# A three-stage layer in one launch: a step-major copy of a scan's input, one mask moved to ScalarE, a constant first guess, and matmuls ahead of a proof

## The chip, the cores and the metric

The kernel runs on the 8 cores of one Trainium2 chip. Each core computes one of the 8 batch rows with the same program and exchanges nothing with the others. The metric is the device time of the slowest core, in microseconds (us). Five engines work side by side on a core, each through its own queue of instructions in order, and wait for each other by semaphores: TensorE (PE, its weight loads shown as PEld), VectorE (DVE), ScalarE (ACT), GpSimd (POOL) and SyncE (SP), which issues the transfers.

## The reference

A batch row is 512 tokens of 128 features. Four residual blocks follow one another:

```python
x = x + attention(layernorm(x))          # linear attention, 16 heads, depthwise convolution
x = x + moe(layernorm(x))                # 8 experts, the best 2 of each token, silu gate, hidden size 256
x = x + spiking(layernorm(x))            # below
x = x + moe(layernorm(x))                # the same experts once more
```

The spiking block works along the 512 tokens as time. Its neuron is

```python
def lif_step(v, x_t):
    v = v + (x_t - v) * 0.5
    s = (v - 1.0 >= 0)
    v = v * (1.0 - s)                    # a spike resets the state
    return v, s
```

```python
R, K, V = x @ Wr.T, x @ Wk.T, x @ Wv.T   # each goes through lif_step: r, k, v
h = h * 0.9 + k * v;  y = r * h
x1 = layernorm(x + y @ Wo.T) * g1 + b1
s1 = lif_scan(x1 @ W1.T + b1f)           # 512 features ("ffn")
out = lif_scan(s1 @ W2.T + b2f)          # 128 features ("out")
return layernorm(x1 + out) * g2 + b2
```

## The kernel before

The tokens are worked on in two halves, A (0 to 255) and B (256 to 511). The two mixtures of experts give four units, A1, B1 (first) and A2, B2 (second). A unit runs 8 experts, each of two chunks: `up(u, e, c)` on PE, silu on ScalarE, `gate_product` on DVE, then `down(u, e)` on PE one expert later. In B1 and A2 ScalarE weighs the experts' outputs (`weigh`) and PE adds them up (`add`); in A1 and B2 DVE weighs them. `route` on DVE finds each token's two best experts and writes their weights (`comb`), for which every weighing waits. What else has to happen beside a unit is written into its queue by hand: a dictionary says after which expert and chunk, for instance `(4, 1): ffn_out(B)` behind chunk 1 of expert 4. `keep_warm(n)` puts n matmuls without use (bf16, 512 columns) into PE's queue.

**The recurrences.** A neuron's state is a recurrence over time. The kernel keeps u, the state before the reset; then u_t = keep_(t-1) * u_(t-1) + x_t / 2, with keep = 0.5 where u < 1 and 0 where it spiked. DVE's scan instruction computes it if keep is known. So it is guessed first. `segments` cuts a half into segments of 16 steps (8 for the first half of rkv), runs all segments abreast, one step at a time, two DVE instructions a step (`warm_u` or `u` from seg_v and the input, L1139; `seg_v`, the reset state, L1149), and starts each segment early, `WARM_F` = 26 steps for the ffn layer, from zero. The guess is then checked: keep is written from it (`keep_of`, L1169), the scan runs over the half (`scan`, L1175), and its spikes are compared with the guessed ones (`mismatch`). PE sums the mismatches with a column of ones into side2 (L454), ScalarE reads the sum into SBUF (`read_count`, L703), and each engine that needs it loads it into a register. If it is over 0, GpSimd computes the half step by step (`prove_behind`), and `proved` is signalled in either case.

- `ffn_segments` (A, B) reads `f_in`, [128, 4 chunks of features, 26 + 512], one time step of all segments at once: 4 x 16 elements, 16 floats apart. u of the ffn layer lies in `experts_f` in the profile's rows. Its first instruction (a copy, L1143) waits for the four fills of ScalarE (`ffn_fill`, L742).
- `running` holds recurrences that DVE advances by `meanwhile()` between instructions that depend on each other. While half A is checked, ffn_b is running; in A2 three steps of it follow each gate product.
- `ffn_spikes(h)` writes the guessed spikes, for which `ffn_out(h)` on PE waits. `ffn_check(h)` writes f_keep in four instructions on DVE, scans four times and compares.
- `out_check(h)` has no segments. Its guess is d_in itself: keep from d_in, a scan, keep from that scan's result, a second scan, and the comparison.
- On PE half A then runs: `count_ffn`, 9 warmers, `count_out`, `redo_out` (loads the count; runs lif2 again if it is over 0), 3 warmers, `g_tokens` (waits for `proved`; x1 + out for the last layernorm, into side0), 20 warmers, `features(A2)`. DVE's `g_stats` waits for `g_ps`, which the last matmul of `g_tokens` signals.
- For half B, `count_ffn`, `ffn_out`, `count_out`, `redo_out` and `g_tokens` stand beside experts 4 to 6 of A2, and DVE's `ffn_check(B)`, `out_check(B)`, `g_stats(B)` behind chunk 1 of expert 3, expert 4 and expert 6.
- After A2 PE runs `keep_warm(6)` and then `features(B2)`, the transposes with which B2 starts.

```python
for j in tiles:
    ins = v.max_index(best_no[:, j], best[:, j], scores[:, j])
st.did(ins)
st.settle()
st.did(v.tensor_copy(part(best_nof, u.half), part(best_no, u.half)[:, :, 0:TOP]))
st.settle()
```

## Time and profile before

| | |
|---|---|
| median of 3 runs | 207.75 us (207.37 to 208.19) |
| the profiled execution | 207.05 us, of which the span from first to last instruction is 205.2 us |
| spans of the 8 cores | 203.0 to 205.2 us |
| PE, DVE, ScalarE, GpSimd busy | 77%, 75%, 30%, 15% of the span |
| mean granted TensorE clock | 0.908 to 0.929 on the 8 cores |

Times in the rows are us from the start of the span of the slowest core. A matmul's row shows its whole latency, so neighbours overlap; where the text speaks of PE's time for one, it is the distance from start to start. DVE and ScalarE rows overlap a little for the same reason.

### The profile page before, as it was taken

Reading aid. Unit: us, or ns where it says so; the run is one execution under the profiler, and the core shown is the slowest. Engines: PE = TensorE matmul, PEld = TensorE weight load, DVE = VectorE, ACT = ScalarE, POOL = GpSimd, SP = SyncE. Lnnn points to the kernel's source line nnn. Section 1 sums busy time; section 2 is a strip of 40 time slices with the busy share of each in tenths; the row PEclk is TensorE's granted clock in tenths of the full one; section 3 lists DMA queues with packets and bytes.
Section 4 is the critical chain, followed back from the end, with each engine's and each line's share of the span. In section 5 each row is a group of like instructions: output and inputs, shape, how many; then the busy total and the mean of one; then the engine's idle time right before and its main releaser. Section 6 shows DMA issues by size and latency. Waiting matters only on the chain.

```text
span 205.2 us, 3181 instructions; the slowest of 8 cores (203.0 to 205.2 us)
## 1 busy us (share of the span) xinstructions
PE 158.1 (77%) x1004; PEld 124.2 (61%) x1010; DVE 153.4 (75%) x629; ACT 60.6 (30%) x168; POOL 31.5 (15%) x64
## 2 busy tenths in 40 slices
PE   7679969999999997755003973559678979889992
PEld 2359449999999983433001642215478959578991
DVE  2273465866769998988999989997898994547662
ACT  4174103422364541314000060000324344243320
POOL 3236966000200003040000110002200000200000
PEclk9997696999999999999655698588999999999999
DMA  5897000000000000000000000000000000000000
GB/s 99 220 358 256 6 0 0 2 3 0 2 3 0 2 3 0 0 3 0 0 0 0 2 0 3 0 0 0 0 2 3 2 0 5 0 26 0 5 0 26
DMA packets 2818, 5.27 MB, mean 26 GB/s; under 512 B 368, under 2 KB 1648, under 8 KB 2672
## 3 DMA queue, kind: packets, MB, share of 16 engines
q1 hardware_dynamic: 2800, 5.06, 8.3%
q8 instruction: 8, 0.13, 0.3%
q14 instruction: 10, 0.08, 0.1%
HBM read 4.80 MB, written 0.26 MB: 25 GB/s over the span
## 4 chain that ended last, share of the span: by engine, by line
DVE 44%; PE 43%; issue 6%; ACT 2%; POOL 2%; DMA 1%; DVEq 0%; ACTq 0%
PE down_bank L392 11%; DVE seg_v L1149 10%; DVE warm_u L1139 6%; PE down_bank L304 4%; DVE experts_f L1139 3%; PE up_a L292 3%; PE up_b L292 3%; PE up_b L294 3%; PE up_b L293 3%; PE up_a L293 3%; PE up_a L294 3%; PE side L404 2%; DVE hidden L1083 2%; DVE rkv_u L1139 2%; DVE experts_f L1175 2%
## 5 line engine op out<-in xcount | busy, mean ns | idle before, releaser
L304 PE MATMUL down_bank<-warmer 128*128 128x512 bf16 x114 | 35.4, 450 | 3.2 <-ACT wrong_sink L703 1.4
L392 PE MATMUL down_bank<-down_w,hidden 128*128 128x128 f32 x256 | 34.4, 277 | 3.1 <-DVE acc L1098 1.4
L392 PEld LDWEIGHTS down_bank<-down_w,hidden 128*128 128x128 f32 x256 | 31.3, 191 | 4.4 <-issue 3.9
L304 PEld LDWEIGHTS down_bank<-warmer 128*128 128x128 bf16 x119 | 12.9, 113 | 17.6 <-issue 9.3
L1149 DVE SCALAR_TENSOR_TENSOR seg_v<-warm_u 128x64 f32<-128x64 f32 (+2 forms) x106 | 21.4, 214 | 1.2
L454 PE MATMUL side<-mismatch,ones_b 128*1 128x256 bf16 x16 | 3.4, 331 | 22.1 <-DVE mismatch L1206 17.7
L643 ACT ACTIVATE silu<-up_a 128x256 f32<-128x256 f32 x32 | 12.3, 383 | 27.1 <-PE up_a L294 22.5
L292 PE MATMUL up_a<-x_hi,experts_lo 128*128 128x256 f32 x56 | 19.1, 340 | 0.9 <-DVE hidden L1083 0.8
L1083 DVE TENSOR_TENSOR hidden<-silu,up_a 128x256 f32<-128x256 f32 x32 | 13.4, 417 | 7.3 <-ACT silu L643 7.3
L292 PE MATMUL up_b<-x_hi,experts_lo 128*128 128x256 f32 x64 | 18.5, 289 | 0.2 <-DVE hidden L1083 0.2
L293 PE MATMUL up_b<-x_hi,experts_hi 128*128 128x256 f32 x64 | 18.3, 286 | 0.0
L294 PE MATMUL up_b<-x_lo,experts_hi 128*128 128x256 f32 x64 | 18.3, 286 | 0.0
L1083 DVE TENSOR_TENSOR hidden<-silu,up_b 128x256 f32<-128x256 f32 x32 | 13.4, 419 | 4.6 <-ACT silu L643 3.7
L454 PEld LDWEIGHTS side<-mismatch,ones_b 128*1 128x1 bf16 x16 | 1.1, 90 | 25.1 <-DVE mismatch L1206 19.5
L293 PE MATMUL up_a<-x_hi,experts_hi 128*128 128x256 f32 x56 | 16.0, 285 | 0.0
L294 PE MATMUL up_a<-x_lo,experts_hi 128*128 128x256 f32 x56 | 15.9, 285 | 0.0
L643 ACT ACTIVATE silu<-up_b 128x256 f32<-128x256 f32 x32 | 12.3, 384 | 9.7 <-PE up_b L294 9.6
L1139 DVE SCALAR_TENSOR_TENSOR warm_u<-seg_v,f_in 128x64 f32<-128x64 f32 x50 | 13.1, 262 | 0.7
L672 ACT ACTIVATE weighted<-down_bank,comb 128x128 f32<-128x128 f32 x30 | 9.4, 364 | 14.0 <-PE down_bank L392 12.1
L292 PEld LDWEIGHTS up_b<-x_hi,experts_lo 128*128 128x128 f32 x64 | 12.5, 196 | 0.4 <-DVE hidden L1083 0.4
L293 PEld LDWEIGHTS up_b<-x_hi,experts_hi 128*128 128x128 f32 x64 | 12.5, 196 | 0.0
L294 PEld LDWEIGHTS up_b<-x_lo,experts_hi 128*128 128x128 f32 x64 | 12.5, 195 | 0.0
(213 smaller groups left out, 309.2 us busy)
## 6 DMA issues: line engine op xcount, KB each, us to landing
experts_f<-in_experts SPq DMA_DIRECT2D x4, 512.0 KB, 10.1
down_w<-in_down SPq DMA_DIRECT2D x1, 1024.0 KB, 12.5
x_tok<-in_x SPq DMA_DIRECT2D x1, 256.0 KB, 2.9
attn_w<-in_attn_w SPq DMA_DIRECT2D x1, 256.0 KB, 4.9
rkvo_w<-in_rkvo SPq DMA_DIRECT2D x1, 256.0 KB, 10.7
lif_w<-in_lif_w SPq DMA_DIRECT2D x1, 256.0 KB, 11.2
lif_f<-in_lif_w SPq DMA_DIRECT2D x1, 256.0 KB, 12.4
out_x<-moe_out SPq DMA_DIRECT2D x2, 128.0 KB, 1.9
```

The lines of the kernel that those rows point to most:

```text
L292: mm(out, w_lo, m_hi, start=True, stop=False)
L293: mm(out, w_hi, m_hi, start=False, stop=False)
L294: return mm(out, w_hi, m_lo, start=False, stop=True)
L304: mm(bank[:], warmer[:, 0:P], warmer[:], start=True, stop=True)
L392: last = mm(down_bank[:, at * C:(at + 1) * C], hidden[:, e % 2, c, j * P:(j + 1) * P], down_w[:, e, c], start=(c == 0), stop=(c == CHUNKS ...
L404: mm(where, ident, flat(weighted[:, e % 2]), start=False, stop=(e == weighed_aside(u) - 1))\
L454: ins = mm(side2[0:1, 0:HN], ones_b[:], mismatch[:, c], start=(c == 0), stop=(last and c == columns[-1]))
L643: activation(silu[:, c, span(u.half)], up_banks[c][0][:, 0:HN], ACT.Silu).then_inc(s.silu_done, 1)
L672: last = activation(weighted[:, e % 2, at], down_bank[:, at * C:(at + 1) * C], ACT.Copy, scale=comb[:, j, e:e + 1])
L1083: v.tensor_tensor(hidden[:, e % 2, c, span(u.half)], silu[:, c, span(u.half)], up_banks[c][1][:, 0:HN], ALU.mult).then_inc(s.gated, 1)
L1139: done[n] = chain.did(v.scalar_tensor_tensor(u_i, seg_v[h][:, c:d, 0:count], HALF, x_i, ALU.mult, ALU.add))
L1149: done[n] = chain.did(v.scalar_tensor_tensor(seg_v[h][:, c:d, 0:count], u_i, V_TH, u_i, ALU.is_lt, ALU.mult))
```

## The change

1. **Step-major input.** ScalarE writes the ffn layer's input twice: first into a new buffer `f_steps`, [128, 4, 16 steps, 2 + 32 segments], in which one step of all segments of a half is a run of 16 floats, then as before into `f_in`, which loses its 26 columns in front. `segments` reads f_steps for the ffn layer; the scans read f_in. PE's second use of the banks waits for the later fills.
2. **f_keep on ScalarE.** `ffn_keep(h)` on ScalarE writes f_keep of the half from f_spike in one activation over 128x1024, before `out_fill(A)` for half A and behind silu(4, 0) of A2 for half B. `ffn_check` on DVE loses its four instructions, advances ffn_b by two steps instead, and waits for `kept`.
3. **Constant half.** The first scan of `out_check` takes a buffer filled with 0.5, written once by GpSimd, instead of keep from d_in.
4. **g follows the count.** `g_tokens(h)` comes right behind `count_out(h)` and no longer waits for `proved`. A new `g_proved(h)` loads the count, repeats lif2 and g_tokens if it is over 0, and then issues one matmul of 128x1 that signals `g_ps`. For half A: count, g_tokens, 3 warmers, g_proved, 20 warmers. For half B: g_tokens behind count_out at expert 5, g_proved behind chunk 1 of expert 6.
5. **No warmer.** keep_warm(6) ahead of features(B2) goes.
6. **No cast.** `route` compares best_no (uint32) itself with the experts' numbers; best_nof and its cast go.

```diff
-        f_in = sb("f_in", [P, FCH, WARM_F + N])
+        f_in = sb("f_in", [P, FCH, N])
+        F_LEAD = -(-WARM_F // LONG)
+        f_steps = sb("f_steps", [P, FCH, LONG, F_LEAD + N // LONG])
...
+            def g_tokens(h):
+
+                pe.wait_ge(s.twice_done, 1)
+                pe.wait_ge(of_half[h].wrong_found, 3)
+                if h == B:
+                    pe.wait_ge(of_half[A].lo_done, MOES)
...
+            def g_proved(h):
 
                 no, to = check_no(BEHIND, h), of_half[h]
                 pe.wait_ge(s.wrong_read, no + 1)
@@
                 with pe.If(count > 0):
                     pe.wait_ge(to.redone_f, 1)
                     lif2(h, to.redone_ps)
+                    pe.wait_ge(to.proved, BEHIND + 1)
+                    g_tokens(h)
+                mm(side2[:, 0:1], warmer[:, 0:P], warmer[:, 0:1], start=True, stop=True).then_inc(to.g_ps, 1)
@@
             count_out(A)
-            redo_out(A)
+            g_tokens(A)
             keep_warm(3)
-            g_tokens(A)
+            g_proved(A)
             keep_warm(20)
@@
-                               5: lambda: count_out(B), (6, 1): lambda: redo_out(B),
-                               6: lambda: g_tokens(B)})
+                               5: lambda: (count_out(B), g_tokens(B)), (6, 1): lambda: g_proved(B)})
@@
-            keep_warm(6)
             features(B2)
@@
+                first, last = F_LEAD + h * (HN // LONG), F_LEAD + (h + 1) * (HN // LONG)
+
                 for k in range(FCH):
                     act.wait_ge(to.lif1_ps, k + 1)
-                    activation(f_in[:, k, WARM_F + h * HN:WARM_F + (h + 1) * HN], wide_banks[k][:, 0:HN], ACT.Identity,
+                    activation(f_steps[:, k, :, first:last].rearrange("p r s -> p s r"),
+                               wide_banks[k][:, 0:HN].rearrange("p (s r) -> p s r", r=LONG), ACT.Identity,
                                scale=HALF, bias=half_b1[:, k:k + 1]).then_inc(to.f_filled, 1)
+                for k in range(FCH):
+                    activation(f_in[:, k, span(h)], wide_banks[k][:, 0:HN], ACT.Identity,
+                               scale=HALF, bias=half_b1[:, k:k + 1]).then_inc(to.f_filled, 1)
+
+            def ffn_keep(h):
+
+                act.wait_ge(of_half[h].spiked, 1)
+                activation(f_keep[:, :, h * HN + 1:(h + 1) * HN + 1], f_spike[:, :, span(h)], ACT.Copy,
+                           scale=-HALF, bias=HALF).then_inc(of_half[h].kept, 1)
@@
-                st.settle()
-                st.did(v.tensor_copy(part(best_nof, u.half), part(best_no, u.half)[:, :, 0:TOP]))
+                meanwhile()
                 st.settle()
@@
-                        x_i = layer.x[:, c:d, first:first + reach:seg]
+                        if layer is ffn:
+
+                            row, at = (i - warm) % LONG, F_LEAD + h * count + (i - warm) // LONG
+                            x_i = f_steps[:, c:d, row, at:at + count]
+                        else:
+                            x_i = layer.x[:, c:d, first:first + reach:seg]
@@
             def ffn_check(h, between=nothing):
-                rescan(ffn, h, between=between)
+                between()
+                if h == B:
+
+                    dve.wait_ge(of_half[A].proved, ffn.check + 1)
+                meanwhile(2)
+                dve.wait_ge(of_half[h].kept, 1)
+                dve.wait_ge(of_half[h].f_filled, 2 * FCH)
+                for c in range(FCH):
+                    ins = st.did(scan(ffn, h, c))
+                    meanwhile()
+                st.settle(ins)
@@
                 dve.wait_ge(of_half[h].d_filled, 1)
-                rescan(out, h, d_in)
+                if h == B:
+
+                    dve.wait_ge(of_half[A].proved, BEHIND + 1)
+                ins = st.did(v.tensor_tensor_scan(d_u[:, 0, span(h)], all_half[:], d_in[:, 0, span(h)],
+                                                  d_u[:, 0, HN - 1:HN] if h else 0.0, ALU.mult, ALU.add))
+                meanwhile()
+                st.settle(ins)
                 rescan(out, h)
```

## Rows read from the trace of the kernel before

**Rows 1.** The page: its span and the shares of the chain that ended last.
```profile
span 205.2 us, 3181 instructions; the slowest of 8 cores (203.0 to 205.2 us)
...
DVE 44%; PE 43%; issue 6%; ACT 2%; POOL 2%; DMA 1%; DVEq 0%; ACTq 0%
```
**Rows 2.** DVE's groups, 96 to 106 us: line, operation, output<-inputs, shapes, count | busy us, mean ns | idle before.
```profile
L1139 DVE SCALAR_TENSOR_TENSOR warm_u<-seg_v,f_in 128x64 f32<-128x64 f32 x16 | 4.2, 264 | 0.0
...
L1149 DVE SCALAR_TENSOR_TENSOR seg_v<-warm_u 128x64 f32<-128x64 f32 x16 | 3.6, 222 | 0.0
```
**Rows 3.** DVE's groups over the whole span.
```profile
L1139 DVE SCALAR_TENSOR_TENSOR experts_f<-seg_v,f_in 128x64 f32<-128x64 f32 x32 | 8.7, 271 | 0.8
```
**Rows 4.** ScalarE's groups over the whole span.
```profile
L608 ACT ACTIVATE experts_hi<-experts_f 128x1024 fp32r<-128x1024 f32 x4 | 4.0, 1048 | 2.3 <-DMA experts_f<-in_experts 2.3
L742 ACT ACTIVATE f_in<-up_b,half_b 128x256 f32<-128x256 f32 x4 | 1.8, 474 | 0.0
```
**Rows 5.** Timeline, half B's input: start us, us, engine, line, operation, count [idle before].
```profile
122.28 0.91 ACT L742 ACTIVATE f_in<-up_b,half_b 128x256 f32<-128x256 f32 x2
...
123.41 0.21 DVE L1143 COPY warm_u<-f_in 128x64 f32<-128x64 f32 x1
```
**Rows 6.** Timeline, DVE in the checks of half A.
```profile
124.87 0.69 DVE L1239 TENSOR_SCALAR f_spike<-experts_f 128x1024 bf16<-128x1024 f32 x1
...
126.28 0.68 DVE L1175 TENSOR_TENSOR_SCAN experts_f<-f_keep,f_in 128x256 f32<-128x256 bf16 x1
...
132.74 0.29 DVE L1169 TENSOR_SCALAR d_keep<-d_in 128x256 bf16<-128x256 f32 x1
...
133.12 0.68 DVE L1175 TENSOR_TENSOR_SCAN d_u<-d_keep,d_in 128x256 f32<-128x256 bf16 x1
```
**Rows 7.** Timeline, the check of half B in A2.
```profile
160.65 0.38 ACT L643 ACTIVATE silu<-up_a 128x256 f32<-128x256 f32 x1 [0.16 <-PE up_a L294]
...
161.50 2.67 DVE L1175 TENSOR_TENSOR_SCAN experts_f<-f_keep,experts_f,f_in 128x256 f32<-128x256 bf16 x4
```
**Rows 8.** Timeline, from half A's count to the statistics of g.
```profile
135.67 0.27 PE L454 MATMUL side<-mismatch,ones_b 128*1 128x256 bf16 x1 [1.07 <-DVE mismatch L1206]
...
136.26 0.19 ACT L703 ACTIVATION_READ_ACCUMULATOR wrong_sink<-side 1x1 f32 x1
...
137.32 1.46 PE L304 MATMUL down_bank<-warmer 128*128 128x512 bf16 x3 [1.38 <-ACT wrong_sink L703]
...
138.58 0.63 PE L550 MATMUL side<-consts,x1T 128*128 128x128 f32 x2
...
139.99 0.50 DVE L959 BATCH_NORM_STATS2 ln_g_stats<-side 128x6 f32<-128x128 f32 x2 [1.14 <-PE side L551]
```
**Rows 9.** Timeline, PE in experts 5 and 6 of A2.
```profile
170.80 0.98 PEld L392 LDWEIGHTS down_bank<-down_w,hidden 128*128 128x128 f32 x8
...
172.25 0.38 PE L550 MATMUL side<-consts,x1T 128*128 128x128 f32 x2
```
**Rows 10.** Timeline, from A2 to B2.
```profile
177.74 0.60 DVE L971 TENSOR_SCALAR resn<-res,ln_res_mv,ln_res_rstd 128x128 f32<-128x128 f32 x2 [1.14 <-POOL ln_res_rstd L800]
...
178.78 1.24 PE L304 MATMUL down_bank<-warmer 128*128 128x512 bf16 x5
...
179.85 0.38 PE L298 MATMUL side<-consts,resn 128*128 128x128 f32 x2
```
**Rows 11.** Timeline, the route of B1 (first row) and of B2.
```profile
58.30 0.26 DVE L1072 TENSOR_TENSOR pick<-pick,top_w 128x16 f32<-128x16 f32 x2 [0.32 <-ACT top_w L660]
...
185.81 0.17 DVE L1061 CAST best_nof<-best_no 128x4 f32<-128x4 uint32 x1
...
186.01 0.26 DVE L1066 TENSOR_TENSOR pick<-consts,best_nof 128x16 f32<-128x16 f32 x2
```
**Rows 12.** Stretches: busy us (instructions) of PE, PEld, DVE, ACT, POOL, then the granted clock.
```profile
28.00:29.50 1.50, 0.07 (x1) 0.07 (x2) 1.30 (x6) 0.00 (x0) 1.32 (x3) 1.00 0.00 0
...
31.00:32.50 1.50, 1.50 (x10) 1.50 (x9) 0.42 (x1) 0.75 (x2) 1.37 (x2) 0.56 0.00 0
```

More of the change, by code:

```diff
@@ L8 @@
 Unit = namedtuple("Unit", "no moe half")
-Layer = namedtuple("Layer", "check x u keep spike warm")
+Layer = namedtuple("Layer", "check x lead u keep spike warm")
 class Steps:
@@ L154, in build_program @@
         d_spike = sb("d_spike", [P, 1, N], bf16)
-        rkv = Layer(IN_FRONT, rkv_in, rkv_u, rkv_keep, rkv_spike, WARM_RKV)
-        ffn = Layer(BEHIND, f_in, f_u, f_keep, f_spike, WARM_F)
-        out = Layer(BEHIND, d_in, d_u, d_keep, d_spike, 0)
+        rkv = Layer(IN_FRONT, rkv_in, WARM_RKV, rkv_u, rkv_keep, rkv_spike, WARM_RKV)
+        ffn = Layer(BEHIND, f_in, 0, f_u, f_keep, f_spike, WARM_F)
+        out = Layer(BEHIND, d_in, 0, d_u, d_keep, d_spike, 0)
         warm_u = [sb(f"warm_u{h}", [P, FCH, HN // SHORT]) for h in range(HALVES)]
@@ L165, in build_program @@
         h_decay = sb("h_decay", [P, HN])
+        all_half = sb("all_half", [P, HN])
         redo_u, redo_kept, redo_h = sb("redo_u", [P, FCH]), sb("redo_kept", [P, FCH]), sb("redo_h", [P, 1])
@@ L202, in build_program @@
             z_done zT_ps zT_done rkv_ps rkv_filled y_done wo_ps x1n_done x1T_ps x1T_done lif1_ps f_filled
-            spiked lif2_ps d_filled g_ps x2b_done wrong_found proved redone_f redone_ps redone_d chain""".split()
+            spiked kept lif2_ps d_filled g_ps x2b_done wrong_found proved redone_f redone_ps redone_d chain""".split()
         of_half = [namedtuple("HalfSignals", half_signals)(*[sem(f"{n}_{h}") for n in half_signals])
@@ L530, in ffn_out @@
                 lif2(h, to.lif2_ps)
-            def redo_out(h):
+            def g_tokens(h):
[3 more added lines that the diff above has]
+                    pe.wait_ge(of_half[A].lo_done, MOES)
+                for n, j in enumerate(tiles_of(h)):
+                    where, t = side0[:, n * P:(n + 1) * P], slice(j * P, (j + 1) * P)
+                    mm(where, x1T[:, t], ident, start=True, stop=False)
+                    mm(where, d_spike[:, 0, t], twice[:], start=False, stop=True)
+            def g_proved(h):
                 no, to = check_no(BEHIND, h), of_half[h]
@@ L539, in redo_out @@
                     lif2(h, to.redone_ps)
-            def g_tokens(h):
-                to = of_half[h]
-                pe.wait_ge(s.twice_done, 1)
-                pe.wait_ge(to.proved, BEHIND + 1)
-                if h == B:
-                    pe.wait_ge(of_half[A].lo_done, MOES)
-                for n, j in enumerate(tiles_of(h)):
-                    where, t = side0[:, n * P:(n + 1) * P], slice(j * P, (j + 1) * P)
-                    mm(where, x1T[:, t], ident, start=True, stop=False)
-                    last = mm(where, d_spike[:, 0, t], twice[:], start=False, stop=True)
-                last.then_inc(to.g_ps, 1)
+                    pe.wait_ge(to.proved, BEHIND + 1)
+                    g_tokens(h)
+                mm(side2[:, 0:1], warmer[:, 0:P], warmer[:, 0:1], start=True, stop=True).then_inc(to.g_ps, 1)
             attention()
@@ L766, in _ @@
             ffn_fill(B)
+            ffn_keep(A)
             out_fill(A)
@@ L770, in _ @@
             features(A2)
-            mixture(A2, {4: lambda: out_fill(B), 5: lambda: count_behind(B)})
+            mixture(A2, {(4, 0): lambda: ffn_keep(B), 4: lambda: out_fill(B), 5: lambda: count_behind(B)})
             features(B2)
@@ L785, in _ @@
             g.memset(h_decay[:], DECAY)
+            g.memset(all_half[:], HALF)
             for layer in (rkv, ffn, out):
@@ L788, in _ @@
             g.memset(rkv_in[:, :, 0:WARM_RKV], 0.0)
-            st.did(g.memset(f_in[:, :, 0:WARM_F], 0.0))
+            st.did(g.memset(f_steps[:, :, :, 0:F_LEAD], 0.0))
             st.settle()
@@ L863, in run @@
                 with pool.Fori(0, HN) as t:
-                    g.tensor_tensor(u_now, kept, layer.x[:, :, bass.ds(t + (layer.warm + start), 1)], ALU.add)
+                    g.tensor_tensor(u_now, kept, layer.x[:, :, bass.ds(t + (layer.lead + start), 1)], ALU.add)
                     pool.drain()
@@ L1173, in scan, with rescan @@
                 start = layer.u[:, c, HN - 1:HN] if h else 0.0
-                first = layer.warm + h * HN
+                first = layer.lead + h * HN
                 return v.tensor_tensor_scan(layer.u[:, c, span(h)], layer.keep[:, c, span(h)],
                                             layer.x[:, c, first:first + HN], start, ALU.mult, ALU.add)
-            def rescan(layer, h, guess=None, between=nothing):
+            def rescan(layer, h, guess=None):
                 n, kept = layer.u.shape[1], []
@@ L1183, in rescan @@
                     meanwhile()
-                between()
                 if h == B:
```

6 lines of the change are left out of this document (2 added, 4 removed).

## The prediction, made before the changed kernel ran

> **What bounds the kernel now.** I read the chain that ended last first. It is shared between DVE and PE, with little waiting on DMA [rows 1], so no single engine is the bound and each edit has to be placed in its stage. The timeline of 76 to 180 us, read next, gives three stages. From 86 to 147 us DVE is the chain: it runs the segment recurrences of rkv and ffn, then the two checks of half A, and PE runs warmers beside it. From 147 to 180 us (mixture A2) DVE and PE hand the chain back and forth. From 180 us to the end PE has it. The groups of DVE in 96 to 106 us show what a step costs [rows 2]. The same table over the whole span shows what a step costs once its output is spread too [rows 3].
>
> The profiled execution took 207.05 us, of which 205.2 are the span [rows 1]; the median of the three runs is 207.75. The sum below is made against 207.05 and the difference carried to the median.
>
> **Part 1: step-major input.** A warm-up step reads f_in every 16th float and takes 264 ns; the seg_v step of the same 128x64 size, all of it in runs of 16, takes 222 [rows 2]. The layout removes that difference: 42 ns. The 25 warm-up steps of half A that read f_in all lie on the DVE chain, between 96 and 115 us: 25 x 0.042 = 1.05, taken as **-1.0**. Those of half B are fillers. They count only where DVE has nothing else to do, in the nine fillers ahead of half A's out check, five of them reads: **-0.2**; the rest are hidden by the latency of the instructions that they stand between. The 16 later steps of each half also write f_u every 16th float. With spread input and output they take 271 ns [rows 3], only 9 more than the input alone costs, so the penalty looks like that of the worst operand and I take 0 for them; the other bound is 32 x 0.05 = -1.6.
>
> These rows agree with the Trainium skill (Vector Engine (DVE) Microarchitecture Reference, section 5.2), by which a port loses about 0.65 cycle an element unless neighbours come in pairs, whether it reads or writes, and the losses only partly add. By it the later steps gain next to nothing, as taken.
>
> ScalarE pays for the layout. Its four fills per half now write f_steps with 136 bytes between neighbours. Before, one took 474 ns [rows 4], and nothing here shows ScalarE writing spread. The lower bound is no loss; the upper is DVE's loss per element, 42/64 = 0.66 ns x 256 = 0.17 us for each. Half B's last fill ended at 123.19 and its first reader, the copy, started at 123.41, just behind the instruction before it [rows 5], so about 0.1 us of cover is left; half A's pair stands alike. Behind the copy are queued the last steps of ffn_a, f_spike and everything after. Per half the loss is 4x - 0.1. With x = 0.1, between the ends since ScalarE spends more time per element anyway, 8x - 0.2 = **+0.6** (0 to +1.15). The four extra fills of f_in per half run behind these on an idle ScalarE: 4 x 0.45 = 1.8 us, done at about 125.1, ahead of f_spike's end. They cost 0; if they were late they would delay ffn_keep one for one.
>
> **Part 2: f_keep on ScalarE.** Half A: f_spike ended at 124.87 + 0.69 = 125.56 and the first scan started at 126.28 [rows 6]. One ScalarE activation over 128x1024 takes about 1.05 us, as the split of experts does [rows 4]. With two handoffs of 0.05 the scan starts at 126.72: **+0.45**. The four DVE instructions that go were cheaper than the wait; the two fillers put in their place are work that has time later. Half B: ffn_keep stands behind silu(4,0), which started at 160.65 and ended at 161.03; 1.05 more and a handoff give 162.14 against 161.50 [rows 7]: **+0.65**. Queued behind the scans are mismatch, then gate_product(4,0), then PE's up(5,0), which waits for it: it is on the chain. Were silu(4,0) not in front, the price would be about 0.3.
>
> **Part 3: constant half.** In out_check the first keep goes. Its start to the scan's start was 133.12 - 132.74 = 0.38 [rows 6], for half A **-0.4** and for half B **-0.4** (gate_product(5,0) and up(6,0) stand behind it). With the inputs of the reference the halved ffn output never reaches the threshold, so either guess leads to the same result and no correction is run.
>
> **Part 4: g ahead of the proof.** Half A [rows 8]: the count matmul at 135.67, ScalarE's reading ended at 136.45, PE went on at 137.32 after the register load (0.87), three warmers to 138.58, g's matmuls, and DVE's statistics at 139.99 after 1.14 us idle. PE set this, not POOL's proof. Now g starts at about 136.1, takes 1.2, the warmers 1.3, the closing small matmul 0.3: 138.9. The load, ready at 137.3, runs under them if PE's queue holds them. That it does is seen in half B, where the same load stands between up(6,1) and down(5), and the first weight load of down(5) starts at 170.80 without a gap [rows 9]. DVE was free at 138.85, and about 0.25 earlier with six cheaper fillers, so 138.6 is its own bound. The warmers took 0.42 each there, twice those ahead of B2 [rows 10], so the clock was at 1.2 GHz. Gain 1.1 (it stays so) to 1.4 (2.4 GHz, since PE no longer idles first): **-1.2**. Half B: g's matmuls (from 172.25 [rows 9]) move ahead of up(6,0). They delay it and are gone later; the extra small matmul is **+0.1**. The statistics of half B come earlier, but the chain there is PE's.
>
> The Trainium skill (TensorE: Matmul & The Clock Gate, Architectural detail) gives TensorE's queue 64 places; eleven instructions would fit. By that the load is hidden, and -1.2 stands; without it the third rival's price holds.
>
> **Part 5: no warmer.** The six warmers before features(B2) ran from 178.57 (the first is not in the trace) to 179.85, five of them shown from 178.78 [rows 10]. Resn was ready at 177.74 + 0.60 = 178.34, so PE did not need the time: 6 x 0.21 = **-1.25**. What PE then waits for is one handoff to ScalarE and back.
>
> **Part 6: the cast.** 186.01 - 185.81 = 0.20 per route [rows 11]. In A1, A2 and B2 the path goes comb, weighting, next down: 3 x 0.2 = **-0.6**. In B1 the pick product waited 0.32 us for ScalarE's top_w [rows 11] and would wait longer: 0. The larger memsets on POOL come before the input has landed: 0.
>
> **Sum:** -1.0 - 0.2 + 0.6 + 0.45 + 0.65 - 0.4 - 0.4 - 1.2 + 0.1 - 1.25 - 0.6 = -3.25. That is 203.8 for the profiled execution and **204.5 us** for the median.
>
> **Rivals.**
> First, ScalarE's spread writes cost about as much as doubling the fill. With x = 0.37 (another 1.4 ns an element, twice DVE's loss), 8x - 0.2 = 2.8 in place of 0.6: 206.7. For it: the distance is 34 words, larger than DVE's 16, and the copies have no cover. 
> Second, on the other side: the same place, each fill beyond x = 0.63. There 8x - 0.2 exceeds the other terms' 3.85 and the 0.5% of resolution. At x = 0.75 (over twice its present time) the kernel takes 209.7. Chance 0.03; no row hints at it.
> Third, the register load is not hidden behind the warmers: statistics at 138.6 + 0.87 + 0.2 = 139.65, a gain of 0.35 in place of 1.2: 205.35. Half B's row speaks against, though the matmuls ahead of it there were others. Chance 0.12.
> Fourth, without the warmers the clock falls at the start of B2, as in A1 after PE idled: a mean of 0.56 in 31.0 to 32.5 us, after a stretch of 1.5 us in which PE was busy for 0.07 [rows 12]. Some 3.5 us at 1.2 instead of 2.4 GHz cost about 1.65 there: 206.1. Against: ahead of B2 PE has no such stretch. Chance 0.07.
> Fifth, writes cost nothing where reads do (on both engines): x = 0, later steps of half A cheaper by 16 x 0.05: 203.1. Chance 0.08.
> My forecast has the rest, 0.58.
>
> **How the numbers follow.** The low end takes in the fifth rival, 202.9; the high end the third and fourth and the lower part of the first: 206.4. A measurement of this kernel tells about 0.5%, 1.0 us, from no change. Forecast, third, fourth and fifth lie beyond that on the fast side (0.85 in all); the first is split, and with errors of small terms adding up I give faster 0.85, within 0.5% 0.11, slower 0.04.
>
> **What would show it.** Warm-up steps near 222 ns and later steps still at 270; the fills of f_steps near 0.57 us and DVE idle before both copies; first scan 1.15 us after f_spike's end; DVE's idle time before the statistics of half A down from 1.14 to below 0.3; features(B2) right behind the last addition at full clock. The prediction is wrong if the fills take over 0.7 us, if the statistics follow the count by more than 3.5 us, or if the clock is below 1 after 178 us.

## The result, and the profile after

The changed kernel took 205.37 us (median of four runs, 204.29 to 205.71) beside 207.81 for the kernel before on the same chip: ratio 0.988, 95% interval 0.984 to 0.992. A second set of runs of the same kernel (c1 below) gave 204.86 beside 207.96, ratio 0.988. The forecast was 204.5.

The measured time is that of the slowest core, so I read the cores first. For each: span and mean granted clock.

```profile
core 0: 202.2 us, clock 0.907
core 1: 200.9 us, clock 0.923
core 2: 203.2 us, clock 0.898
core 3: 199.7 us, clock 0.927
core 4: 200.0 us, clock 0.913
core 5: 203.8 us, clock 0.897
core 6: 200.2 us, clock 0.914
core 7: 200.7 us, clock 0.914
```

The eight cores do the same work, yet two of them, those with the lowest clock, are 2.4 and 3.0 us above the median (200.8). In the kernel before, the slowest core (205.2) was 0.9 us above its median (204.4). The median core gained 3.5 us in the profiled executions, the slowest only 1.4 [rows 1]. The change did what it says, and something else gave part of it back.

Where each gain lies is read from the starts of named instructions on VectorE (DVE). This table is worked out from both traces, us from one start to the next (unless it says end), median of eight cores. The end of the rkv check is the end of DVE's write of `conv` behind it. A microsecond lost on one or two cores doesn't move a median, so the falls of the clock are kept apart.

```
stage                                           before  after  forecast
first fill A (ScalarE) -> copy A                  1.96   2.22   +0.3
copy A -> end of half B's rkv check              16.67  15.81   -1.0
copy B -> f_spike A                               1.46   1.33   (fillers -0.2)
f_spike A -> first ffn scan A                     1.41   1.82   +0.45
ffn mismatch A -> first out scan A                3.89   3.35   -0.4
out mismatch A -> statistics of g, A              4.66   3.19   -1.2
comb A2 -> f_spike B                              5.60   5.26    0
f_spike B -> first ffn scan B                     1.42   2.34   +0.65
ffn mismatch B -> first out scan B                2.20   1.81   -0.4
end of last resn (DVE) -> last transpose (PE)     1.63   0.59   -1.25
x_lo -> comb, A2                                  7.67   7.47   -0.2
x_lo -> comb, B2                                  5.92   5.77   -0.2
```

**Step-major input.** DVE's groups over the whole span (line, operation, output<-inputs, shapes, count | busy us, mean ns | idle before), then ScalarE's two groups of the new fill.

```profile
L1158 DVE SCALAR_TENSOR_TENSOR warm_u<-seg_v,f_steps 128x64 f32<-128x64 f32 x50 | 11.0, 221 | 0.7
L1158 DVE SCALAR_TENSOR_TENSOR experts_f<-seg_v,f_steps 128x64 f32<-128x64 f32 x32 | 8.5, 266 | 0.8
...
L746 ACT ACTIVATE f_steps<-up_a,half_b 128x256 f32<-128x256 f32 x4 | 2.7, 730 | 1.9 <-PE up_a L514 1.8
L746 ACT ACTIVATE f_steps<-up_b,half_b 128x256 f32<-128x256 f32 x4 | 2.6, 718 | 0.2
```

The warm-up steps went from 264 to 221 ns and the later ones only from 271 to 266 [rows 2, 3], both as forecast. The fill went from 474 [rows 4] to 718 or 730 ns, well past the 0.57 expected and past the 0.7 that I had named as a sign of being wrong. The timeline of half B on the slowest core shows why it cost so little:

```profile
121.52 1.23 ACT L746 ACTIVATE f_steps<-up_a,half_b 128x256 f32<-128x256 f32 x2 [0.79 <-PE up_a L514]
...
122.52 1.18 ACT L746 ACTIVATE f_steps<-up_b,half_b 128x256 f32<-128x256 f32 x2
...
123.73 0.20 DVE L1162 COPY warm_u<-f_steps 128x64 f32<-128x64 f32 x1
```

Two fills of 0.72 us occupy 1.23, not 1.44: they overlap. The third begins 1.00 after the first. Before, the four began at 0, 0.43, 0.86 and 1.29 and ended at 1.77. That was PE's pace and not ScalarE's: each fill waits for the matmul of its chunk, their starts lie 0.85 apart where the clock is at half, and the later copies into f_in, which wait for nothing, start 0.36 apart. Now the fills begin at 0, 0.52, 1.00 and 1.48 and end at 2.19. Only the last one's tail is paid in full, 0.42 us in all. In half B the cover took it (the distance from the rkv check to the copy stayed 10.50), in half A 0.26 showed.

**The check of half A**, slowest core:

```profile
125.06 0.69 DVE L1257 TENSOR_SCALAR f_spike<-experts_f 128x1024 bf16<-128x1024 f32 x1
...
125.79 1.06 ACT L756 ACTIVATE f_keep<-f_spike 128x1024 bf16<-128x1024 bf16 x1 [0.77 <-DVE f_spike L1257]
...
126.88 0.69 DVE L1194 TENSOR_TENSOR_SCAN experts_f<-f_keep,f_in 128x256 f32<-128x256 bf16 x1 [0.73 <-ACT f_keep L756]
```

The scan starts 1.13 after f_spike's end (forecast 1.15), with DVE idle for 0.73 [rows 6]. **Half B** in A2, slowest core:

```profile
158.72 0.39 ACT L645 ACTIVATE silu<-up_a 128x256 f32<-128x256 f32 x1 [0.16 <-PE up_a L297]
...
159.00 1.05 ACT L756 ACTIVATE f_keep<-f_spike 128x1024 bf16<-128x1024 bf16 x1
...
160.14 2.68 DVE L1194 TENSOR_TENSOR_SCAN experts_f<-f_keep,experts_f,f_in 128x256 f32<-128x256 bf16 x4 [1.65 <-issue]
...
164.13 0.60 PE L457 MATMUL side<-mismatch,ones_b 128*1 128x256 bf16 x4 [1.73 <-DVE mismatch L1272]
```

f_keep stands right behind silu(4,0), as worked out from [rows 7]. The last row matters most: PE, whose next work is the count, now idles 1.73 us. Before, it idled 1.14 there:

```profile
165.49 0.60 PE L454 MATMUL side<-mismatch,ones_b 128*1 128x256 bf16 x4 [1.14 <-DVE mismatch L1244]
```

What followed in the changed kernel, as stretches of this core and of core 3 (busy us and count of PE, PEld, DVE, ACT, POOL, then granted clock, DMA share, GB/s):

```profile
165.00:168.00 3.00, 3.00 (x17) 3.00 (x16) 2.70 (x7) 0.77 (x2) 0.00 (x0) 0.53 0.00 0
...
178.00:183.00 5.00, 4.20 (x30) 3.69 (x30) 1.88 (x5) 2.04 (x7) 0.00 (x0) 1.00 0.09 26
```

```profile
165.00:168.00 3.00, 3.00 (x25) 2.76 (x25) 1.07 (x4) 1.58 (x6) 0.00 (x0) 1.00 0.03 8
```

Core 5 runs at 0.53, about 1.2 GHz, in the midst of A2, where PE is the chain; core 3 stays at 2.4 GHz. The same happened on core 2. From the out mismatch of half B to the end of resn those two took 11.24 and 11.28 us, the other six 9.67 to 9.70: 1.6 us each, and they are the two slowest. From 178 to 197 us the clock is full on every core, so the start of B2 without its warmer is sound. Near the end it falls again (from 197.8 us on core 3, 202.7 on core 5), as it did before (from 201.5 us at the earliest); the stretch from the last transpose to the end did not grow, 25.0 against 25.2 us.

**The proof.** Slowest core, from half A's count to g's statistics:

```profile
135.57 0.27 PE L457 MATMUL side<-mismatch,ones_b 128*1 128x256 bf16 x1 [0.27 <-DVE mismatch L1224]
...
135.77 0.49 PE L543 MATMUL side<-consts,x1T 128*128 128x128 f32 x2
...
136.48 0.81 PE L307 MATMUL down_bank<-warmer 128*128 128x512 bf16 x3
...
137.22 0.18 PE L556 MATMUL side<-warmer 128*128 128x1 bf16 x1
...
138.43 0.49 DVE L975 BATCH_NORM_STATS2 ln_g_stats<-side 128x6 f32<-128x128 f32 x2
```

The statistics follow the count by 2.86 us instead of 4.32 [rows 8], and DVE no longer waits. The three warmers take 0.81 instead of 1.46: the clock is full where it was half. The register load leaves no gap at 137.22.

**From A2 to B2**, slowest core:

```profile
177.59 0.60 DVE L987 TENSOR_SCALAR resn<-res,ln_res_mv,ln_res_rstd 128x128 f32<-128x128 f32 x2 [1.14 <-POOL ln_res_rstd L816]
...
178.67 0.38 PE L301 MATMUL side<-consts,resn 128*128 128x128 f32 x2
```

The transpose starts 1.08 after resn's start instead of 2.11 [rows 10]. PE has no idle time ahead of it: it comes straight from the last additions of A2, as before it came straight from its warmers.

### The profile page after: what moved, and what is told of

The parts are those of the page before. It is cut to its first block, busy times and chain, and to the rows that moved or that the text cites. A ratio compares the mean times of both kernels' runs of the same rounds, so it can differ in the third digit from the quotient of the medians.

```text
span 203.8 us, 3176 instructions; the slowest of 8 cores (199.7 to 203.8 us)
## 1 busy us (share of the span) xinstructions
PE 158.7 (78%) x1006; PEld 125.2 (61%) x1006; DVE 149.0 (73%) x615; ACT 66.7 (33%) x178; POOL 31.7 (16%) x65
## 4 chain that ended last, share of the span: by engine, by line
PE 49%; DVE 33%; ACT 6%; issue 5%; POOL 4%; DMA 2%; DVEq 0%; ACTq 0%
PE down_bank L395 13%; DVE seg_v L1168 6%; DVE warm_u L1158 4%; PE down_bank L307 3%; PE up_b L295 3%; PE up_b L296 3%; PE up_b L297 3%; PE up_a L295 3%; PE up_a L296 3%; PE side L407 3%; PE up_a L297 3%; PE side L301 2%; DVE experts_f L1194 2%; DVE rkv_u L1158 2%; DMA x_tok<-in_x 2%
## 5 line engine op out<-in xcount | busy, mean ns | idle before, releaser
L395 PE MATMUL down_bank<-down_w,hidden 128*128 128x128 f32 x256 | 35.3, 282 | 2.6 <-DVE acc L1112 1.4
L307 PE MATMUL down_bank<-warmer 128*128 128x512 bf16 x113 | 34.6, 452 | 1.3 <-POOL warmer L795 1.3
L395 PEld LDWEIGHTS down_bank<-down_w,hidden 128*128 128x128 f32 x256 | 32.2, 196 | 3.9 <-issue 3.4
L307 PEld LDWEIGHTS down_bank<-warmer 128*128 128x128 bf16 x113 | 12.3, 113 | 15.5 <-issue 8.0
L1158 DVE SCALAR_TENSOR_TENSOR warm_u<-seg_v,f_steps 128x64 f32<-128x64 f32 x50 | 11.0, 221 | 0.7
```

The source lines that it names most:

```text
L307: mm(bank[:], warmer[:, 0:P], warmer[:], start=True, stop=True)
L395: last = mm(down_bank[:, at * C:(at + 1) * C], hidden[:, e % 2, c, j * P:(j + 1) * P], down_w[:, e, c], start=(c == 0), stop=(c == CHUNKS ...
L1158: done[n] = chain.did(v.scalar_tensor_tensor(u_i, seg_v[h][:, c:d, 0:count], HALF, x_i, ALU.mult, ALU.add))
```

## The experiments

All were timed in five rounds against the kernel before (207.96, 207.57 and 207.46 us in the three sets); ratios are to it, with 95% intervals. "Slowest" and "median core" are medians of spans over a kernel's runs; for the kernel before they are 205.6 to 206.2 and 204.0 to 204.1.

**c1_control**: the changed kernel again.

> The changed kernel once more, unchanged, beside the others of this call. Both theories: ratio to the kernel before 0.983 to 0.992. Theory 1 (the wait): on one to three of the 8 cores the clock falls at about 165 us, after PE waited 1.7 us for half B's mismatch; those cores end 1.4 us or more behind the others and set the time. Theory 2 (chance): a fall there is as frequent in any kernel, and this one merely met it.

204.86 us, 0.988 (0.983 to 0.992); slowest 203.05, median core 201.17. Four of eight cores had the fall (it begins between 162 and 164 us on them), more than the one to three expected.

**c2_keep_b_first**: half B's f_keep in front of silu(4,0).

```diff
-            mixture(A2, {(4, 0): lambda: ffn_keep(B), 4: lambda: out_fill(B), ...
+            mixture(A2, {3: lambda: ffn_keep(B), 4: lambda: out_fill(B), ...
```

> ffn_keep(B) ahead of silu(4,0) instead of behind it. Theory 1: the scans of half B start 1.82 us after f_spike's start as in half A (2.34 now), so the path shortens by 0.5 us on every core, PE's wait for the mismatch falls from 1.7 to about 1.2 us, the fall of the clock at 165 us goes on most cores, and the slowest core gains 1.5 to 2 us against the control. Theory 2: 0.5 us and the falls stay as frequent.

203.68 us, 0.981 (0.977 to 0.985). f_spike to scan in half B fell from 2.34 to 1.87, PE's idle time ahead of the count from 1.73 to 1.27, and no core's clock fell there. The slowest core gained 1.2 us on c1 (201.85), less than the 1.5 to 2 expected; the median core is at 200.05.

**c3_warm_gap**: the wait of PE filled, nothing else.

```diff
-            mixture(A2, None, {4: lambda: count_ffn(B), (4, 1): ...
+            mixture(A2, None, {4: lambda: (pe.wait_ge(s.wrong_read, 3), keep_warm(6, side2), count_ffn(B)), (4, 1): ...
```

> Six warmers on side2 ahead of half B's count in A2, in the time in which PE waits for the mismatch (1.7 us; six warmers take 1.3). Nothing else is shortened. Theory 1: the clock no longer falls at 165 us on any core, the median core is as in the control within 0.1 us, and the slowest core comes 1 to 1.6 us nearer to it. Theory 2: falls at 165 us stay, slowest core unchanged.

203.96 us, 0.982 (0.978 to 0.987); slowest 202.15, median core 200.35. On its slowest core:

```profile
162.38 1.46 PE L307 MATMUL side<-warmer 128*128 128x512 bf16 x6
164.27 0.60 PE L457 MATMUL side<-mismatch,ones_b 128*1 128x256 bf16 x4 [0.43 <-DVE mismatch L1272]
```

PE idles 0.43 instead of 1.73; DVE's distances are unchanged; no core's clock fell there. The slowest core gained 0.9 us on c1. The median core gained 0.8, where 0.1 was expected: the falls were too frequent in c1 to leave its median alone. The interval overlaps c1's, so the 0.9 us between them is not proved by the times alone. The traces carry it, counted over all kernels:

```
PE idle ahead of half B's count      cores whose clock fell behind it
1.72 to 1.75 (after, c1, c4, d1-d4)  13 of 56
at most 1.28 (c2, c3, d5, e1)         0 of 32
1.14 to 1.19 (before, f1, f2)         0 of 24
```

With the long wait the clock stayed up on 43 of 56 cores, so the wait makes a fall possible and not certain; what decides on a single core these runs don't show.

**c4_walk**: the same destination, filled in runs of 16, while PSUM is read every 16th float.

```diff
-                    activation(f_steps[:, k, :, first:last].rearrange("p r s -> p s r"),
-                               wide_banks[k][:, 0:HN].rearrange("p (s r) -> p s r", r=LONG), ...
+                    activation(f_steps[:, k, :, first:last],
+                               wide_banks[k][:, 0:HN].rearrange("p (s r) -> p r s", r=LONG), ...
```

> The fills of f_steps walk in the order of the output: they write runs of 16 floats and read PSUM every 16th float, instead of the reverse. If ScalarE's extra time (474 to about 725 ns) is the price of spread writes into SBUF, a fill takes 474 to 560 ns and the copies start 0.2 to 0.4 us earlier per half. If a spread read of PSUM costs as much or more, a fill takes 725 ns or more and the path is 0 to 1 us longer.

204.47 us, 0.984 (0.979 to 0.989). ScalarE's groups, to be read against 718 and 730 above:

```profile
L746 ACT ACTIVATE f_steps<-up_a,half_b 128x256 f32<-128x256 f32 x4 | 1.9, 477 | 2.3 <-PE up_a L514 2.3
L746 ACT ACTIVATE f_steps<-up_b,half_b 128x256 f32<-128x256 f32 x4 | 1.9, 478 | 0.8 <-PE up_b L514 0.8
```

So the spread write into SBUF costs about 0.24 us per 256 elements, and a spread read of PSUM costs nothing. First fill to copy A is 1.97, the value of the kernel before. The total can't be told from c1's. On four of its eight cores the way from the rkv check to copy B took 11.4 to 11.5 us instead of 10.25, and the clock fell at 118 to 120 us; e1 below shows why.

**d1_g_behind_proof**: part 4 undone.

```diff
-                pe.wait_ge(of_half[h].wrong_found, 3)
+                pe.wait_ge(of_half[h].proved, BEHIND + 1)
...
-            g_tokens(A)
-            keep_warm(3)
-            g_proved(A)
+            g_proved(A)
+            keep_warm(3)
+            g_tokens(A)
```

> The changed kernel with part 4 alone undone: register load, three warmers, g's matmuls behind the proof, g_ps signalled by the last of them; for half B likewise. Theory 1 (register load and warmers run under one another in the changed kernel): from half A's last comparison to the statistics of g 4.65 us instead of 3.20, the kernel 1.4 us slower than the changed one (ratio to the kernel before about 0.994 against 0.988). Rival (the load runs after the warmers in either order): the distance grows by 0.35 us at most and the ratio stays.

205.06 us, 0.988 (0.984 to 0.992): no different from c1. On its slowest core:

```profile
135.14 0.27 PE L457 MATMUL side<-mismatch,ones_b 128*1 128x256 bf16 x1 [0.28 <-DVE mismatch L1222]
...
136.79 0.82 PE L307 MATMUL down_bank<-warmer 128*128 128x512 bf16 x3 [1.38 <-ACT wrong_sink L703]
...
138.26 0.49 DVE L973 BATCH_NORM_STATS2 ln_g_stats<-side 128x6 f32<-128x128 f32 x2 [0.17 <-PE side L544]
```

The old order, with its idle 1.38 us, needs only 3.12 us from count to statistics when the clock is full. The stage took 3.45 us on five cores, 3.91 on one and 4.59 and 4.66 on the two where the clock had fallen at 135 to 139 us.

The new order gains 0.26 us there at full clock, and what stands behind it takes that back. In both kernels PE's next work is 20 warmers and then the first transpose of features(A2), for which it waits; first the changed kernel's slowest core, then d1's:

```profile
144.28 0.44 PE L301 MATMUL side<-consts,resn 128*128 128x128 f32 x2 [2.54 <-ACT resn L698]
144.12 0.44 PE L301 MATMUL side<-consts,resn 128*128 128x128 f32 x2 [1.59 <-ACT resn L696]
```

With g's matmuls and the three warmers done early, PE idles 2.54 us instead of 1.59 (1.01 and 1.17 on two cores of d1). In the changed kernel and in c1 the clock then fell at 141 to 148 us on all 16 cores, in d1 on none of 8. From g's statistics to f_spike B d1 takes 19.16 to 19.19 us on its eight cores. Over the seven kernels that share this stretch (the changed one, c1 to c4, d1, d2) the 13 cores without that fall take 19.16 to 19.19 us, the 43 with it 19.17 to 19.76, on average 19.52. In half B g's earlier matmuls cost 0.15 us between the out mismatch and the last transpose (10.12 in d1, 10.27 in the changed kernel).

**f1_part4_alone** and **f2_before_warmed** try this on the kernel before. f1 takes the same lines as d1, the other way round. f2:

```diff
             ffn_out(A)
+            keep_warm(6)
             count_ffn(A)
-            keep_warm(9)
+            keep_warm(11)
```

> The kernel before with part 4 alone: g's matmuls right behind the count, the three warmers and the branch behind them, g's readers awaiting one small matmul. Theory 1, what the stage from the outer layer's last mismatch to ln_g's first statistics lost in the change (4.66 to 3.19 us) was TensorE's clock, which other parts kept up: the clock falls here at 136 us as in the kernel before, and the stage loses only what lies between its reader's signal and the end of g's matmuls at half clock; 3.9 to 4.6 us, total 0.1 to 0.7 us below the kernel before. Theory 2, the part is worth the whole 1.4 us whatever the clock, since the matmuls no longer stand behind read, warmers and register load: the stage is 3.2 us, total 1.2 to 1.5 us below the kernel before.

> The kernel before with 6 added warmers ahead of half A's feed-forward count and 11 instead of 9 behind it, and nothing else. Theory 1, the clock made the stage long: the granted clock stays at its upper level from 131 to 141 us on most cores, the stage from the outer layer's last mismatch to ln_g's first statistics falls from 4.66 to about 3.4 us with g's matmuls still behind the proof, total 0.8 to 1.3 us below the kernel before. Theory 2, the place of g's matmuls made it long: at full clock the stage stays over 4.2 us, and the total changes by under 0.4 us.

f1: 207.03 us, 0.997 (0.995 to 1.000). The stage is 3.45 us (3.43 to 3.51) on every core, the two at half clock included (3.51). Neither number was expected: 3.2 by the second theory, 3.9 or more by the first. Core 6 of f1, whose clock was at half there, shows why:

```profile
134.24 0.37 PE L454 MATMUL side<-mismatch,ones_b 128*1 128x256 bf16 x1 [1.46 <-DVE mismatch L1207]
134.54 0.80 PE L553 MATMUL side<-consts,x1T 128*128 128x128 f32 x2
...
135.88 1.49 PE L304 MATMUL down_bank<-warmer 128*128 128x512 bf16 x3
...
137.16 0.21 PE L542 MATMUL side<-warmer 128*128 128x1 bf16 x1
137.41 0.50 DVE L960 BATCH_NORM_STATS2 ln_g_stats<-side 128x6 f32<-128x128 f32 x2
```

Even at half clock the new order is done at 137.37, just when DVE's own fillers are (DVE shows no idle time). With the old order the stage is 3.45 at full clock and 4.66 at half; with the new one it is 3.45 at either, and 3.19 once the fillers are step-major. So part 4 is worth 1.2 us where the clock is down and at most 0.26 where it is up; and that the stages behind gave back (from half A's out mismatch to f_spike B 22.6 us on d1's cores at full clock, 22.4 to 23.0 after). f1's median core gained 1.1 us (202.9 against 204.0), its slowest 0.4 (205.2 against 205.6); what gives the rest back on the slowest core its one trace, which has no outlier, doesn't show.

f2: 207.98 us, 1.002 (0.999 to 1.005). The added warmers failed at their task: they were done early, PE still idled 2.1 us ahead of `count_out` on seven cores and 1.38 ahead of the three warmers, the clock fell again between 134 and 145 us on all cores, and the stage stayed 4.55 to 4.67. It confirms half clock and 4.66 together, but not the converse, which rests on d1. What keeps the clock up there in d1 stays open: PE's idle time ahead of half A's `count_out` was 1.05 to 2.52 us in the kernel before and at most 0.61 in d1, but no run changes that wait alone.

**d2_warmer_back**: part 5 undone.

```diff
+            keep_warm(6)
             features(B2)
```

> The changed kernel with the six warmers ahead of features(B2) put back. In the changed kernel the last transpose starts 0.59 us behind the end of resn, so resn and no longer PE is last there. Theory 1: the warmers push it to about 1.5 us behind resn and the kernel is 0.9 to 1.0 us slower, less than the 1.25 forecast, since resn took the place as last. Rival (the warmers save clock in B2): the stages of B2 get shorter by as much and the time is equal.

206.2 us, 0.994 (0.991 to 0.997), by the ratios 1.25 slower than c1. resn's end to the last transpose rises from 0.59 to 1.88, by 1.29. So the premise was wrong and the forecast of part 5 right: resn is not last in the changed kernel. PE goes from the additions to the transposes without idle time in both, and the six warmers cost their full time.

**d3_no_steps**: part 1 undone (f_in with its 26 columns again, four fills, `segments` reads f_in).

> The changed kernel with the step-major buffer alone undone: one fill a chunk into f_in, the segments read it every 16th float. Theory 1 (from the stages): copy to the end of half B's rkv check +0.86 us, the last steps of ffn_a +0.13, the nine fillers +0.15, and the fills 0.26 (half A) and 0.2 to 0.4 (half B) earlier: 0.5 to 0.8 us slower than the changed kernel. Rival (the fills eat the gain): within 0.2 us.

205.65 us, 0.991 (0.989 to 0.994): about 0.7 us slower than c1 by the ratios, whose intervals overlap. The stages went back to 1.96, 16.67 and 1.45.

**d4_half_back**: part 3 undone.

```diff
-                ins = st.did(v.tensor_tensor_scan(d_u[:, 0, span(h)], all_half[:], d_in[:, 0, span(h)], ...
-                meanwhile()
-                st.settle(ins)
+                rescan(out, h, d_in)
                 rescan(out, h)
```

> The changed kernel with its constant half undone: both halves' check of the outer layer write d_keep before their first scan again. Theory 1, each kept write was worth what the stage shows (0.54 us in half A and 0.39 us in half B): the stages from the last feed-forward mismatch to the first d_u scan go from 3.35 and 1.81 us to about 3.8 and 2.2 us, and the run gets 0.7 to 0.9 us slower, to 205.7 us. Rival, the write only fills time in which VectorE would wait for the fill of d_in: the stage grows by under 0.15 us in each half and the time stays at 204.9 us.

205.29 us, 0.991 (0.987 to 0.994), not told apart from c1. The two stages went to 3.69 and 2.20 as expected (+0.34, +0.39), but half B's out mismatch to the end of resn fell from 9.68 to 9.38. The rows of DVE's first gate product with a wait behind that mismatch show where: core 3 of the changed kernel, then core 2 of d4.

```profile
167.00 0.42 DVE L1097 TENSOR_TENSOR hidden<-silu,up_a 128x256 f32<-128x256 f32 x1 [1.64 <-ACT silu L645]
167.40 0.42 DVE L1097 TENSOR_TENSOR hidden<-silu,up_a 128x256 f32<-128x256 f32 x1 [1.35 <-ACT silu L645]
```

DVE waits there for a silu that follows PE's matmuls. What DVE gained in the check of half B it mostly waits longer for PE: 0.30 of the 0.39 us.

**d5_keep_on_dve**: part 2 undone.

```diff
+                kept = [st.did(keep_of(ffn, ffn.u, h, c)) for c in range(FCH)]
...
-                meanwhile(2)
-                dve.wait_ge(of_half[h].kept, 1)
...
-            ffn_keep(A)
```

> The changed kernel with f_keep written by VectorE again, in four instructions per half (two more fillers stand later, so that ffn_b has advanced as far when A2 begins). Theory 1: from f_spike's start to the first scan 1.41 us in both halves instead of 1.82 and 2.34, so 0.4 + 0.9 = 1.3 us faster on the median core, and PE's wait for half B's mismatch is 1.1 us instead of 1.7, so that the clock does not fall at 165 us: the slowest core gains as much or more. Rival: the ScalarE version has freed VectorE for work that counts, and undoing it gains less than 0.5 us.

202.95 us, 0.978 (0.975 to 0.981); slowest 201.15, median core 199.03. f_spike to scan is 1.42 and 1.41, and the clock at 165 us fell on no core. Its interval lies below c1's: part 2 made the kernel slower. Against c3, which has part 2's waits and not its falls, the median core gained 1.32 us (200.35 to 199.03), and the two waits make 0.41 + 0.93 = 1.34. The two extra steps of half B that part 2 brought stay in d5, so f_spike B keeps the 0.34 us that it had come earlier.

**e1_best**: d5, c4, 4 warmers in c3's place, and keep_warm(28) for keep_warm(20).

> The changed kernel with f_keep written by VectorE again, the step-major fill written in runs of 16 (read from PSUM with stride), 4 added warmers ahead of half B's count and 28 warmers instead of 20 ahead of the second mixture. Theory, the parts add up: 202.95 us of the kernel with f_keep on VectorE alone, less 0.24 us on the way from the first fill to the copy, less 0 to 0.4 us for the clock that no longer falls at 142 to 148 us: 202.3 to 202.8 us, and no stretch at half clock between 140 and 200 us on any core. Rival, the fall at 142 to 148 us costs nothing, since VectorE sets the pace there, and the added warmers push a matmul group behind them: 202.9 us or up to 0.4 us above it.

202.85 us, 0.977 (0.973 to 0.980): no better than d5. The 0.25 us of the fill is there (1.96), and the clock stays up from 140 to 148 us, but DVE's distances there are d5's (7.11 and 7.17), since DVE sets the pace. And on five cores the rkv check's end to copy B grew from 10.25 to between 11.3 and 11.6. Such a core is 3; its timeline on PE, and its stretch behind, with the granted clock third from the end:

```profile
111.95 2.97 PE L307 MATMUL down_bank<-warmer 128*128 128x512 bf16 x13
116.48 0.44 PE L301 MATMUL side<-consts,k_tok 128*128 128x128 f32 x2 [1.56 <-ACT k_tok L698]
```

```profile
118.00:122.00 4.00, 3.66 (x10) 2.01 (x8) 2.77 (x13) 2.58 (x7) 0.00 (x0) 0.57 0.00 0
```

And core 5, without it, in the same two views:

```profile
112.66 3.67 PE L307 MATMUL down_bank<-warmer 128*128 128x512 bf16 x13
116.68 0.44 PE L301 MATMUL side<-consts,k_tok 128*128 128x128 f32 x2 [0.35 <-ACT k_tok L698]
```

```profile
118.00:122.00 4.00, 2.20 (x10) 1.40 (x9) 3.73 (x19) 3.23 (x8) 0.00 (x0) 1.00 0.00 0
```

The 13 warmers that are meant to hold the clock run in 2.97 us when it is full and in 3.67 when part of them is at half. The fast ones end early, PE idles 1.56 us, and the clock falls in the stage behind. In c4 and e1, which share the shorter fill, that fall hit 9 of 16 cores, in the other step-major kernels 5 of 64. Why the shorter fill should make it more frequent isn't shown.

## Why the prediction was right, and where not

The range held the time and the side was right; the point was 0.9 us too low, or 0.7 by c1's ratio. By its own steps:

- **Part 1** (-0.6 with its fills): 0.7 by d3. Two errors cancelled. The fill's busy time was far above x = 0.1 (0.25), which by my 8x - 0.2 would have cost 1.8. That met one of my signs of being wrong, and the reason for a small x (ScalarE spends more time an element anyway) failed: it loses 0.94 ns an element, VectorE 0.66. The formula was wrong too: it added busy times, while consecutive activations overlap and PE's matmuls, not ScalarE, had set the 0.43 from start to start. So about 0.06 came per start and the longer tail once. That the errors met is luck. For an activation the first rival's mechanism was there, at two thirds of its price: the Trainium skill's 2.50 against 1.05 ns an element (Vector Engine (DVE) Microarchitecture Reference, section 5.2) carried to ScalarE gave 0.37 us, these runs 0.24. The overlap itself stands in the Trainium skill (ScalarE: Activation LUTs, What ACT_TABLE_LOAD costs), which has back-to-back activations overlap by about 93 ns; here it was about 0.12 us between the plain fills of f_in that wait for nothing (c4: 480 ns long, 356 apart) and about 0.23 us between spread ones.
- **Part 2** (+0.45, +0.65): +0.41 in half A. In half B the wait grew by 0.92 and f_spike came 0.34 earlier, net +0.58. The waits were priced well, and they were a loss from the start. The failed step is at the words "it is on the chain": I priced the delay and didn't ask what PE's longer idle time does to the clock. That is worth 1.6 us on the cores that it hits, and six of the seven profiled executions with the long wait had at least one such core. By d5 part 2 costs about 1.0% in all, 2.1 us, where 1.1 were forecast: 1.3 of waits, as the median cores of c3 and d5 show, and 0.8 of falls, as those of c1 and c3 show.
- **Part 3** (-0.8): the two stages show -0.54 and -0.39, but by d4 it is 0.34 in half A and 0.39 in half B, of which 0.30 go into the wait for PE's next silu: about 0.4 net, and the times can't tell it from nothing. The step that failed is "gate_product(5,0) and up(6,0) stand behind it": they do, but PE soon sets the pace again.
- **Part 4** (-1.2, +0.1): the stage gave -1.47, but undone on the changed kernel it costs nothing (d1), and alone it gives 0.4 us, 0.6 by the ratio (f1). The load is hidden, so the third rival fell. What failed is the base: the warmers' 0.42 each belonged to a half clock that isn't there in most cores of the changed kernel whichever way g stands. And an earlier g leaves PE idle for longer ahead of features(A2), where the clock then falls; the forecast had only the gain of the clock in it. In half B +0.15 against +0.1.
- **Part 5** (-1.25): undone 1.29, by the ratios 1.25. The stage shows only -1.04 since part 4 makes resn end 0.25 earlier beside PE's work (1.88 from resn's end to the last transpose in f1, where part 4 stands alone, 1.63 before). **Part 6** (-0.6): -0.20 in A2, -0.15 in B2 and -0.14 in A1 on cores at full clock (from x_lo to comb 5.88 against 6.02), nothing in B1; no run undoes it alone.
- **The fourth rival**, a fall of the clock at B2, did not happen: 1.00 from 178 to 197 us. I looked for the clock only where warmers were taken out. It fell where a wait had grown.

The stages together gave the median core what was forecast: -3.5 in the profiled executions, -2.7 to -2.9 over all runs, against -3.25. The slowest core of eight pays for every fall that any core has. c3, which removes those at 165 us, ran 0.9 us faster than c1, about the distance between forecast and measurement.

That the sum came so near owes something to luck, for the parts don't add up. Undone one by one they are worth 0.7 (part 1), -2.1, 0.6 (part 3, by the ratios), 0 and 1.25 us, with 0.5 for part 6 from the stages: 0.9 us together, where the change gained 2.5. The stages account for most of the rest: the 1.2 us of g's stage come either by the new order (f1) or by a clock that other parts keep up (d1), so undoing part 4 alone doesn't lose them, and the 0.34 us by which f_spike B comes earlier stay in d5.

## What to carry to other kernels

Price a wait twice: for what is queued behind it, and for what the waiting TensorE does to its own clock; 0.6 us more idle time here turned into 1.6 us on one core in four, and with eight cores the slowest counts. The same holds for a gain: work that TensorE finishes earlier can leave it idle for longer. Before summing a stage's gains, ask whether they hold with the clock of the changed kernel, and whether the engine that gained only waits longer for the next one. Moving work to an idle engine is a loss when its single instruction (1.05 us here) is longer than the gap that it replaces (0.72 us from f_spike's end to the scan [rows 6]) and someone waits for it.

## What was not expected of the hardware

- **ScalarE, spread access.** Writing 256 floats per partition to SBUF with 136 bytes between neighbours took 718 ns instead of 478, 0.94 ns an element; reading PSUM every 16th float cost nothing (477). Back to back, the spread fills started about 0.48 us apart, plain ones 0.36.
- **The clock is a matter of the single core.** A fall costs, by place: 1.05 us in A1 (x_lo to comb 5.88 or 6.93), 1.1 us at 91 to 97 us (first fill to copy A 1.96 or 3.07 before, 2.21 or 3.32 after), 0.9 to 1.4 at 118 to 122, 1.2 at 135 to 140 with the old order, 1.6 at 162 to 168, and at 141 to 148 up to 0.6 in the changed kernel and nothing in d5, where the distances are those of e1, whose clock stays up. The same kernel has it on some cores and not on others. PE idle for 1.72 to 1.75 us was followed by it on 13 of 56 cores; for 1.28 us or less, at that place, on none of 56.
- **Warmers counted for a half clock are too few for a full one.** Twenty took 4.48 us at full clock and left PE idle for 2.5 us before the next transpose; thirteen left 1.56.
